# Attention of a four-layer kernel: scores in pairs of heads, long products moved behind the transposes, norm statistics for all batches in one pass

## The diff under test

In TensorE's program the scores of a group are issued in two halves of two heads, and each half waits only for the exponentials of the two heads before it in the bank order. The values of two groups back, the first v product, the transposes of the next batch's normalized rows and the next batch's first q,k product stand between transpose 1 and the second half; the second q,k product, the second v product and the output projection stand behind transpose 3. The output projection waits for the copy of the next batch's rows out of FBANK, and the next q,k product for the residual addition. In VectorE's program the reciprocals and copies change places to suit, the residual addition goes from group 2 to group 3, and the statistics of batches 1 to 7 are computed once in batch 0. In ScalarE's program the copy of the next rows and the evacuation of q,k go ahead of the exponential of head 3. Functions that the diff calls and does not show are those of the kernel before.

```diff
@@ -416,13 +416,13 @@
                                            start=(k == 0), stop=(k == KD - 1))
             ins.then_inc(v_ps, 1)
 
-        def scores_pe(pe, a, G):
-
-            if G % 2 == 0:
+        def scores_pe(pe, a, G, half):
+
+            if G % 2 == 0 and half == 0:
                 pe.wait_ge(q_sb, 2 * a + G // 2 + 1)
-            at_least(pe, exp_done, HEADS * a + 4 * G)
+            at_least(pe, exp_done, HEADS * a + 4 * G - 2 + 2 * half)
             for t in range(TT):
-                for j in range(4):
+                for j in (2 * half, 2 * half + 1):
                     rows = slice(HP * j, HP * (j + 1))
                     b = bank(SBANK[j], "p (t n) -> p t n", t=TT)
                     ins = nc.tensor.matmul(b[:, t, :], qm[rows, G // 2, G % 2, t * P:(t + 1) * P], kT[rows, G // 2, :],
@@ -462,9 +462,11 @@
                                            probsT[:, 4 * (G % 2) + j, kt, :], start=(kt == 0), stop=(kt == TT - 1))
             ins.then_inc(pv_done, 1)
 
-        def out_pe(pe, a, tail):
+        def out_pe(pe, a, nxt):
             pe.wait_ge(o_sb, 2 * a + 2)
-            if tail:
+            if nxt:
+                pe.wait_ge(xt_ready, a + 3)
+            elif a == NBATCH - 1:
                 pe.wait_ge(x_done, a)
             else:
                 pe.wait_ge(v_sb, 2 * a + 4)
@@ -478,34 +480,34 @@
         def attn_pe(pe, a, prev, nxt, prep):
 
             for G in range(GROUPS):
-                scores_pe(pe, a, G)
+                ta, tG = (a, G - 1) if G else (a - 1, GROUPS - 1)
+                turned = G > 0 or prev
+                scores_pe(pe, a, G, 0)
+                if turned:
+                    turn_probs_pe(pe, ta, tG, 0)
+                    turn_probs_pe(pe, ta, tG, 1)
                 if G >= 2:
                     values_pe(pe, a, G - 2)
                 elif prev:
                     values_pe(pe, a - 1, GROUPS + G - 2)
-                ta, tG = (a, G - 1) if G else (a - 1, GROUPS - 1)
-                turned = G > 0 or prev
+                if G == 1:
+                    v_pe(pe, a, 0)
+                if G == 2 and prep:
+                    pe.wait_ge(v_sb, 2 * a + 2)
+                    prep_turn(pe, a + 1, FBANK)
+                if G == 3 and nxt:
+                    at_least(pe, x_done, a)
+                    qk_pe(pe, a + 1, 0)
+                scores_pe(pe, a, G, 1)
                 if turned:
-                    turn_probs_pe(pe, ta, tG, 0)
-                    turn_probs_pe(pe, ta, tG, 1)
+                    turn_probs_pe(pe, ta, tG, 2)
+                    turn_probs_pe(pe, ta, tG, 3)
                 if G == 0:
                     qk_pe(pe, a, 1)
                 if G == 1:
-                    v_pe(pe, a, 0)
+                    v_pe(pe, a, 1)
                 if G == 2 and prev:
-                    out_pe(pe, a - 1, False)
-                if G == 3 and nxt:
-                    qk_pe(pe, a + 1, 0)
-                if turned:
-                    turn_probs_pe(pe, ta, tG, 2)
-                if G == 1:
-                    v_pe(pe, a, 1)
-                if G == 2 and prep:
-                    at_least(pe, x_done, a)
-                    pe.wait_ge(v_sb, 2 * a + 2)
-                    prep_turn(pe, a + 1, FBANK)
-                if turned:
-                    turn_probs_pe(pe, ta, tG, 3)
+                    out_pe(pe, a - 1, nxt)
 
         def attn_all_pe(pe):
             pe.wait_ge(bank_clear, 1)
@@ -520,7 +522,7 @@
             for j in range(4):
                 turn_probs_pe(pe, last, GROUPS - 1, j)
             values_pe(pe, last, GROUPS - 1)
-            out_pe(pe, last, True)
+            out_pe(pe, last, False)
 
         def v_dve(dve, a, half):
             dve.wait_ge(v_ps, 2 * a + half + 1)
@@ -551,37 +553,66 @@
             xs = x[:, bass.ds(2 * a, TT), :]
             nc.vector.tensor_tensor(xs, bank(FBANK, "p (t n) -> p t n", t=TT), xs, ALU.add).then_inc(x_done, 1)
 
-        def attn_dve(dve, steps, a, prev, nxt, prep):
+        def attn_dve(dve, steps, a, prev, prep):
 
             for G in range(GROUPS):
                 ta, tG = (a, G - 1) if G else (a - 1, GROUPS - 1)
                 turned = G > 0 or prev
+                top_dve(dve, a, G, 0)
                 if turned:
-                    sums_dve(dve, ta, tG, 3)
-                top_dve(dve, a, G, 0)
+                    sums_dve(dve, ta, tG, 2)
                 top_dve(dve, a, G, 1)
                 if turned:
                     probs_dve(dve, ta, tG, 0)
+                    sums_dve(dve, ta, tG, 3)
+                    probs_dve(dve, ta, tG, 1)
+                if G == 0 and a_first(a):
+                    all_stats_dve(dve, steps)
+                if G == 3 and prev:
+                    attn_x_dve(dve, a - 1)
                 top_dve(dve, a, G, 2)
-                if turned:
-                    probs_dve(dve, ta, tG, 1)
-                sums_dve(dve, a, G, 0)
                 top_dve(dve, a, G, 3)
                 if G == 1:
                     v_dve(dve, a, 0)
-                if G == 2 and prev:
-                    attn_x_dve(dve, a - 1)
-                sums_dve(dve, a, G, 1)
                 if turned:
                     probs_dve(dve, ta, tG, 2)
-                sums_dve(dve, a, G, 2)
+                sums_dve(dve, a, G, 0)
+                sums_dve(dve, a, G, 1)
                 if G == 1:
                     v_dve(dve, a, 1)
-                if G == 0 and prep is not None:
-                    prep_stats(dve, steps, prep)
-                    prep_rsqrt(steps)
                 if G == 1 and prep is not None:
-                    prep_apply(dve, a + 1, prep)
+                    all_apply_dve(dve, a + 1, prep)
+
+        def a_first(a):
+            return isinstance(a, int) and a == 0
+
+        ln = small[:, 0:NTILE * 10]
+        lst6 = view(ln[:, 0:6 * NTILE], "p (i n) -> p i n", i=NTILE)
+        lmu, lvar, ltmp, lrs = (view(ln[:, n * NTILE:(n + 1) * NTILE], "p (i n) -> p i n", n=1) for n in range(6, 10))
+
+        def all_stats_dve(dve, steps):
+
+            for i in range(TT, NTILE):
+                ins = nc.vector.bn_stats(lst6[:, i, :], x[:, i, :])
+            steps.link(ins)
+            st, mu_, va_, tm_ = (z[:, TT:, :] for z in (lst6, lmu, lvar, ltmp))
+            nc.vector.tensor_tensor(mu_, st[:, :, 1:2], st[:, :, 4:5], ALU.add)
+            nc.vector.tensor_tensor(tm_, st[:, :, 1:2], st[:, :, 4:5], ALU.subtract)
+            steps.link(nc.vector.tensor_tensor(va_, st[:, :, 2:3], st[:, :, 5:6], ALU.add))
+            nc.vector.tensor_scalar(mu_, mu_, 0.5, None, ALU.mult)
+            nc.vector.tensor_scalar(va_, va_, 1.0 / D, LN_EPS, ALU.mult, ALU.add)
+            steps.link(nc.vector.scalar_tensor_tensor(tm_, tm_, 0.25, tm_, ALU.mult, ALU.mult))
+            steps.link(nc.vector.tensor_tensor(va_, va_, tm_, ALU.add))
+            rsqrt(steps, nc.vector, lrs[:, TT:, :], va_, tm_)
+
+        def all_apply_dve(dve, c, b):
+
+            at_least(dve, xt_ps, c)
+            for t in range(TT):
+                xi, m_, r_ = (z[:, bass.ds(2 * b + t, 1), :] for z in (x, lmu, lrs))
+                ins = nc.vector.tensor_scalar(xn[:, t, :], xi.rearrange("p a n -> p (a n)"), m_.rearrange("p a n -> p (a n)"),
+                                              r_.rearrange("p a n -> p (a n)"), ALU.subtract, ALU.mult)
+            ins.then_inc(normed, 1)
 
         def attn_all_dve(dve, steps):
             nc.vector.memset(bank(OBANK), 0.0)
@@ -589,15 +620,12 @@
                 ins = nc.vector.tensor_tensor(bqm[:, half, :], qmask[:, :], bq[:, half:half + 1].to_broadcast([P, 2]), ALU.mult)
             ins.then_inc(bank_clear, 1)
             prep_norm(dve, steps, 0, 0)
-            attn_dve(dve, steps, 0, False, True, 1)
-            start = steps.n
+            attn_dve(dve, steps, 0, False, 1)
             with dve.Fori(1, NBATCH - 1) as a:
-                steps.turn(start + STEPS_ATTN * (a - 1))
-                attn_dve(dve, steps, a, True, True, a + 1)
-            assert steps.n == STEPS_ATTN, steps.n
+                attn_dve(dve, steps, a, True, a + 1)
             last = NBATCH - 1
-            steps.turn(start + STEPS_ATTN * (last - 1))
-            attn_dve(dve, steps, last, True, False, None)
+            attn_dve(dve, steps, last, True, None)
+            sums_dve(dve, last, GROUPS - 1, 2)
             sums_dve(dve, last, GROUPS - 1, 3)
             for j in range(3):
                 probs_dve(dve, last, GROUPS - 1, j)
@@ -643,17 +671,17 @@
                 if G == 3:
                     o_act(act, a, 0)
                 exp_act(act, a, G, 2)
-                exp_act(act, a, G, 3)
-                if G == 3 and nxt:
-                    qk_act(act, a + 1, 0)
+                if G == 2 and prep:
+                    prep_copy(act, a + 1, FBANK)
                 if G:
                     probs_act(act, a, G - 1)
                 elif prev:
                     probs_act(act, a - 1, GROUPS - 1)
```

(7 more changed lines are left out.)

## The program it belongs to

```python
def _layernorm(x, axis=-1, eps=1e-05):
    m = jnp.mean(x, axis=axis, keepdims=True)
    v = jnp.var(x, axis=axis, keepdims=True)
    return (x - m) / jnp.sqrt(v + eps)
...
def attn(x, Wq, bq, Wk, bk, Wv, bv, Wo, bo):       # 16 heads of 16
    q = _split_heads(x @ Wq.T + bq)
    k = _split_heads(x @ Wk.T + bk)
    v = _split_heads(x @ Wv.T + bv)
    scores = jnp.einsum('bhqd,bhkd->bhqk', q, k) * 0.5
    attn = jax.nn.softmax(scores, axis=-1)
    out = jnp.einsum('bhqk,bhkd->bhqd', attn, v)
    out = out.transpose(0, 2, 1, 3).reshape(B, S, E)
    return out @ Wo.T + bo
...
x = x + attn(_layernorm(x), ...)
x = x + ffn(_layernorm(x), ...)
x = x + gated_delta(_layernorm(x), ...)
x = x + ffn(_layernorm(x), ...)
```

## The kernel as it stood

| what | value |
|---|---|
| median of three runs | 2042.89 us |
| the profiled execution's own time | 2040.02 us |
| its span | 2038.2 us |
| attention: first and last row maximum (line 534) | 34.5 and 306.7 us |
| 100 to 270 us: PE, DVE, ACT, POOL busy | 136.48, 119.09, 101.45, 80.06 of 170 us |
| granted TensorE clock in stretches of 34 us from 101 to 271 us | 0.85, 0.95, 0.85, 0.95, 0.85 of full speed |
| q,k product of half a batch (line 403) | 1.89 us |
| output projection of a batch (line 474), at 157.76 us | 3.62 us |

### One profiled run, no edit

How to read it: one execution, slowest core, us unless ns; L and a number is a source line. 1 busy time by engine, 2 the same in 40 slices (tenths; PEclk the granted TensorE clock), 3 DMA queues, 4 the chain that set the end, 5 groups by cost and what they waited for, 6 DMA issues and landing times.

```text
span 2038.2 us, 37418 instructions
## 1 busy us (share of the span) xinstructions
PE 1744.0 (86%) x10964; PEld 1459.0 (72%) x10964; DVE 1310.9 (64%) x3843; ACT 918.5 (45%) x3071; POOL 918.0 (45%) x2063
## 2 busy tenths in 40 slices
PE   3778787999556999999998999999999997779990
PEld 2556566877445888887887887888888886668670
DVE  4676764322496888887887877878888863352222
ACT  2665662133334555545555455455555542211330
POOL 1544450600546654673574564466556544105006
PEclk9998986999777999999999999999999998869995
DMA  9200000223310111111111111211211121302224
GB/s 326 119 0 0 0 1 1 92 71 107 92 28 13 29 43 42 36 30 42 35 37 47 27 43 37 43 35 29 53 25 40 43 48 26 131 3 104 81 94 129
DMA packets 153895, 111.11 MB, mean 55 GB/s; under 512 B 109808, under 2 KB 139632, under 8 KB 152944
## 3 DMA queue, kind: packets, MB, share of 16 engines
q1 hardware_dynamic: 147568, 92.14, 16.2%
q0 software_dynamic: 6144, 16.79, 2.5%
HBM read 79.78 MB, written 34.21 MB: 56 GB/s over the span
## 4 chain that ended last, share of the span: by engine, by line
PE 73%; DVE 11%; issue 5%; POOL 4%; ACT 3%; DMA 2%; SPq 1%; DVEq 0%; POOLq 0%; ACTq 0%
PE bank L1218 10%; PE bank L1675 5%; PE bank L1384 5%; PE bank L905 5%; PE bank L849 4%; PE bank L928 3%; PE bank L1599 3%; PE bank L1431 3%; PE bank L1316 3%; PE bank L1556 3%; PE bank L1453 2%; PE bank L876 2%; PE bank L445 2%; PE bank L428 2%; POOL arena L1061 2%
## 5 line engine op out<-in xcount | busy, mean ns | idle before, releaser
L1242 DVE SCALAR_TENSOR_TENSOR arena<-bank,convw,arena 128x255 f32<-128x255 f32 (+2 forms) x768 | 327.9, 475 | 19.2 <-ACT arena L1232 10.2
L1218 PE MATMUL bank<-xT,big 128*128 128x256 f32 x1024 | 251.4, 391 | 5.3 <-DVE small L1352 2.9
L1502 POOL TENSOR_TENSOR arena<-arena 128x126 f32<-128x126 f32 (+22 forms) x496 | 177.2, 357 | 132.1 <-DMA arena<-in_eye 96.8
L1218 PEld LDWEIGHTS bank<-xT,big 128*128 128x128 f32 x1024 | 194.5, 197 | 31.1 <-DVE small L1352 3.7
L1504 POOL TENSOR_TENSOR arena<-arena 128x126 f32<-128x126 f32 (+22 forms) x496 | 184.5, 372 | 38.8
L680 POOL TENSOR_TENSOR arena<-arena,rsums 128x512 f32<-128x512 f32 x128 | 130.0, 1039 | 144.5 <-DVE rsums L540 144.5
L1232 ACT ACTIVATE arena<-bank,convw 128x256 f32<-128x256 f32 x256 | 105.6, 468 | 183.2 <-PE bank L1218 183.1
L1648 POOL TENSOR_TENSOR arena<-arena,small 128x1024 f32<-128x1024 f32 x32 | 60.7, 1898 | 277.5 <-DVE small L1640 276.5
L1061 POOL DMA_INDIRECT arena<-ys_rows,posi x64 | 61.7, 963 | 256.2 <-DMA ys_rows<-arena 237.3
L621 ACT ACTIVATE arena<-bank,negmax 128x256 f32<-128x256 f32 x256 | 118.4, 476 | 75.8 <-DVE negmax L534 74.5
L1384 PE MATMUL bank<-big,xT 128*128 128x256 f32 x512 | 127.4, 392 | 0.0
(11 more groups left out here) (285 smaller groups left out, 4382.7 us busy)
## 6 DMA issues: line engine op xcount, KB each, us to landing
wout<-in_wout SPq DMA_DIRECT2D x32, 512.0 KB, 4.2
arena<-xs_rows SPq DMA_DIRECT2D x26, 384.0 KB, 3.5
ys_rows<-arena SPq DMA_DIRECT2D x78, 128.0 KB, 1.7
arena<-u_blocks SPq DMA_DIRECT2D x32, 256.0 KB, 4.1
xs_rows<-in_zero SPq DMA_DIRECT2D x1, 4992.0 KB, 36.0
arena<-in_wde SPq DMA_DIRECT2D x2, 2048.0 KB, 17.2
big<-in_wqkv SPq DMA_DIRECT2D x1, 4096.0 KB, 17.6
u_blocks<-arena SPq DMA_DIRECT2D x128, 32.0 KB, 1.6
```

The lines of the kernel that those rows point to most:

```text
L1218: ins = nc.tensor.matmul(b[:, j, :], wqkv[:, k, w0 + j * P:w0 + (j + 1) * P], xT2[:, par, k, :], start=(k == 0), stop=(k == KD - 1))
L1242: ins = nc.vector.scalar_tensor_tensor(y[:, j, back:], b[:, j, 0:T - back], convw[:, 2 * p + s, 2 * e + j, TAPS - 1 - back:TAPS - back], y ...
L1502: psteps.link(nc.gpsimd.tensor_tensor(t, Yb[:, 0:nt, k:k + 1].to_broadcast([P, nt, w]), Ub[:, k, k + 1:].unsqueeze(1).to_broadcast([P, nt, ...
```

## Measured

The edit cost 1.9% of the run time.

The changed kernel took 2076.44 us, the median of four runs (2071.82 to 2082.24), against 2041.08 us for the kernel before in the same comparison. The ratio is 1.0187, with a 95% interval of 1.016 to 1.0214: slower beyond the noise, by about 2%.

A forecast was written before the change was run, and what follows sets the result against it. Work order around the single shared bank and the loop of scores, maximum, exponential, next scores set attention's period. +2.8 us in some six and a half batches, 18 us, plus 4 us: 2062 us, a little under that sum, range 2028 to 2084.

The forecast's parts named there:

- Slower, since the new waits outweigh the statistics: Whole kernel: new waits in attention cost more than the dropped per-batch statistics save; 2062 us, chance of slower 0.64.
- The statistics hold 3.5 us of the path in each batch: VectorE's per-batch norm statistics delay ready scores; removing them saves 3.5 us in each batch but the last.
- The 4 us for the wide pass: Batch 0: one wide statistics pass on VectorE costs about 4 us more than the pass it replaces.
- Pairs cost about 1.0 us more TensorE time a group: Scores: four heads ran in 1.08 us, each pair takes about 1.0 us; some 3.5 us more TensorE per batch.
- The reciprocals behind two maxima and a copy delay GpSimd's scaling: Plain group: reciprocals of heads 0 and 1 come later, then scaling precedes the transpose; about 1.2 us of new wait.
- The output projection waits for the copy of the turned rows, 1.4 us: Group 2: ScalarE copies the rows only behind exponential 2, so the output projection starts 1.4 us later.
- The chain of group 3: Group 3: q,k product waits for the residual, second scores for it, evacuation for maximum, exponential, copy; group about 11.7 us.
- The walk of a batch, 37.7 us: Attention batch: groups 0 to 3 take about 7.2, 8.1, 10.8 and 11.7 us, against 6.6, 11.5, 9.1 and 7.7.
- A rise in each batch alike: Attention: +2.8 us in each of some six and a half batches, 18 us, plus 4 us for the wide pass.
- The rival, that the waits hide behind the long products and 2022 us come out: Attention: VectorE and ScalarE run ahead, only 3.5 us per batch goes away, giving 2022 us; chance of faster 0.20.

## Looking back

### Why the direction was right and the size too small

Main cause: the scores of heads 2 and 3 of each group stand on TensorE behind the values and the long products, 6.3 us behind those of heads 0 and 1 in the group that starts at 143.39 us of the changed kernel's trace, while the in-order programs of VectorE and ScalarE have other work queued behind the maxima and exponentials of these heads. With that second pair alone moved up ahead of the values, the changed kernel fell from 2076.4 to 2040.9 us. With it alone made late, in the old order and with the new statistics, the kernel rose from 2006.0 to 2116.7 us. By the run that moved it up, the late pair is half of the loss of 70 us that stands against the gain of the new statistics. The other half comes with the rest of the new order, and is only in part taken apart.

The whole, by runs one step apart: the statistics in one pass, 2041.5 to 2006.0 us (-35.5); the new order of transposes and values, second q,k and v products, reciprocals, copies and exponentials, with the pairs adjacent and the wide pass ahead of a maximum, 2027.5 us (+21.5); the pairs parted by two transposes, 2043.2 us (+15.7); the new order around the shared bank, 2040.9 us (-2.3, within the noise); the second pair behind values and long products, 2076.4 us (+35.5). The shares hold for this order of steps.

The total came inside the range partly by luck. The forecast held a saving of 20.5 us and, by its total, about 40 us of new cost; measured were 35.5 and 70. Both were too small by nearly the same factor, and the two misses took most of each other away: the forecast cost with the measured saving would have given about 2047 us, and the measured cost with the forecast saving about 2092 us, which is outside the range.

- **Slower, since the new waits outweigh the statistics: right.** I had said 2062 us in a range of 2028 to 2084, and it took 2076.4. The rise was 35 us and not 20.
- **The statistics hold 3.5 us of the path in each batch: right mechanism, too small.** With the statistics alone changed the kernel gained 35.5 us, where seven times 3.5 less 4 gives 20.5. In the trace 27.1 us of the gain lie in attention, and 11.6 us in later stages whose code is the same, which stays unexplained. The term left out what TensorE does behind such a stall: in the kernel before, the second v product took 1.92 instead of 1.16 us and the next scores 1.57 instead of 1.15 us. I also took 34.95 us for a batch from one pair of scores, where the loop's batches alternate between 34.9 and 37.0 us, 36.17 in the mean; with the new statistics they take 30.66. The 4 us for the wide pass were about right as VectorE's time: in the changed kernel it spent 8.4 us from its first instruction to the next maximum (34.21 to 42.59 us), against 4.8 us for one batch's pass before (38.22 to 42.99 us). But there the pass stands ahead of the third maximum of group 0, and TensorE waits 8.27 us, to 45.12 us, for the scaling that hangs on it. What that wait costs is not measured by itself.
- **Pairs cost about 1.0 us more TensorE time a group: right only where they stand apart.** Issued back to back in the old order they took 1.16 us together, and the kernel with them took 2041.7 against 2041.5 us. Parted by two transposes each takes 1.13 us. Bringing them together in the new order was worth 15.7 us, but only 0.8 us in a batch that ran wholly at the full clock (33.3 against 32.5 us). The rest goes with stretches at half clock, and that the place of the pairs causes them is not shown.
- **The reciprocals behind two maxima and a copy delay GpSimd's scaling: not shown by itself.** It lies within the 21.5 us of the new order with the pairs adjacent, together with exponential 3, the values behind the transposes, the second q,k and v products behind transpose 3 and the place of the wide pass. No run parts these, and how they share the 21.5 us stays open.
- **The output projection waits for the copy of the turned rows, 1.4 us: seen, not a cause of its own.** TensorE waited up to 1.39 us for it in each batch. But with the second pair moved up, the old order around the shared bank took 2043.2 us against 2040.9 with the new one, no difference beyond the noise.
- **The chain of group 3 (residual, q,k product, second scores, third maximum, exponential 2, a copy, evacuation, next scores): right.** TensorE waits 1.28 us ahead of the q,k product and 2.66 us ahead of the next scores, and the group took 11.2 us where 11.7 were forecast. With the evacuation ahead of exponential 2 the kernel took 2052.0 us, 24.5 us less, with the pair still late.
- **The walk of a batch, 37.7 us (its four groups add up to 37.8): right in three groups, too short in one.** In the batch from 143.39 to 183.49 us of the trace groups 1, 2 and 3 took 8.1, 11.2 and 11.2 us, where 8.1, 10.8 and 11.7 were forecast. Group 0, for which I had 7.2 us, took 9.7 (154.54 to 164.24 us). The walk ran at the full clock throughout, but behind its wait of 2.66 us TensorE ran a stretch of 5.75 us at half clock (granted clock 0.50); there pair, transposes and values took 5.96 us instead of 3.28. The loop's batches take 41.0 us in the mean.
- **A rise in each batch alike: incomplete.** Of the 43.0 us by which attention grew in the trace, 24.2 lie between the loop's six output projections. 11.8 us come ahead of the first of them, where the forecast had about 4 for the wide pass and part of a batch's 2.8.
- **The rival, that the waits hide behind the long products and 2022 us come out:** the waits did not hide. VectorE's wait for scores went from 48.2 to 147.3 us. With the statistics alone changed, and so without the new waits, the kernel took 2006 us.

### What to carry to other kernels

A result that several in-order engines wait for must not be parted from its siblings to fill another engine's gap. Ask of each consumer what is queued behind that wait and could have run already: here the move of one call in the producer's program was worth 35 us, and the move of one call in a consumer's program 24 us. When a change joins a clear saving with a reordering, time the saving alone; here it was hidden behind a loss twice its size. Look in the trace for where a gain falls: of 38.7 us between two executions 11.6 lay in stages that nobody had touched. And walk a schedule with the durations at both clocks: here a wait of TensorE of 2.66 us was followed by 5.75 us at half clock.

### What was not expected of the hardware

Applying the statistics (VectorE, 128x256 float32 in and out, both in SBUF) took 0.72 or 0.73 us for the two instructions of a batch in the loop of the kernel before, and 1.46 us in the five batches of the changed kernel's loop that were looked at. The timeline of the changed kernel:

```profile
171.94 2.18 POOL L708 TENSOR_TENSOR arena<-arena,rsums 128x512 f32<-128x512 f32 x2 [3.39 <-DVE rsums L542]
...
172.81 1.46 DVE L613 TENSOR_SCALAR xn<-x,small 128x256 f32 x2
```

Before, it ran at 153.94 us, while GpSimd was idle from 153.78 to 154.81 us. Now it falls upon GpSimd's scaling, and the two scalings take 2.18 us instead of 2.04. The Trainium skill, SBUF — State Buffer, "Who interferes with whom", states that such a VectorE instruction can use a pair of ports that it shares with GpSimd, and that one then waits for the other. The trace agrees: 0.7 us on VectorE and 0.14 us on GpSimd. The new form of the instruction is not the reason. In batch 0 of the kernel before, the old form ran at 48.63 us beside a scaling that lasted to 49.24 us, and took 1.08 us; in batch 0 of the changed kernel the new form shared only 0.28 us with a scaling and took 0.75 us. The effect is small beside the rest, and it comes with the time at which the instruction runs.
